# A new merged step order for the attention and router stage, with the landing wait of the sorted rows on SyncE

### What is the reference?

```python
x = x + L0_xattn(layernorm(x), ctx);  x = x + L0_attn(layernorm(x));  x = x + L0_ffn(layernorm(x))
x = x + L1_xattn(ctx, layernorm(x))
x = x + L1_attn(layernorm(x))     # 16 heads of 64, 32 tokens per sequence, softmax, output projection
x = x + L1_ffn(layernorm(x))      # router over 8 experts, top 2, expert MLPs, plus a shared gated MLP
```

### What was edited?

The strings of the stage "second" are replaced, and the step in which GpSimd waits for the scatter's landing and then frees the row buffer moves to SyncE, behind its load of the next tile.

```diff
--- before.py
+++ after.py
@@ -193,11 +193,11 @@
         sync=("ooo"),
     ),
     "second": dict(
-        tensor=("ooyyyoyoyyyyyoyoyo"),
-        scalar=("ooyooyooooyy"),
-        vector=("yyyyooyoyoooooyyoooyooyooooyyoooyyooyoooooooo"),
-        gpsimd=("yoooo"),
-        sync=("o"),
+        tensor=("oyyyoyyyyoyyooyooy"),
+        scalar=("yooooyooooyy"),
+        vector=("yyyyyyooyooyooooyyoyooyoooooyoyoooooyoooooooo"),
+        gpsimd=("yooo"),
+        sync=("oo"),
     ),
     "third": dict(
         tensor=("yooyo"),
@@ -1119,6 +1119,9 @@
                 if not (isinstance(t[0], int) and t[0] == TRIPS - 1):
                     load_x(sp, following(t))
                 yield
+                sp.wait_ge(s[f"xs_out{lane}"], total(t, 32, 32))
+                sp.sem_inc(s[f"xs_free{lane}"], 1)
+                yield
 
             def transpose_x(pe, t, n):
                 pe.wait_ge(*at(t, f"xn{n}"))
@@ -1452,9 +1455,6 @@
                 for k in range(2):
                     pool.indirect_dma_start(sorted_rows, bass.IndirectOffsetOnAxis(ap=pair_u[:, k:k + 1], axis=0), xs[:, k, :], None).then_inc(
                         s[f"xs_out{lane}"], 16)
-                yield
-                pool.wait_ge(s[f"xs_out{lane}"], total(t, 32, 32))
-                pool.sem_inc(s[f"xs_free{lane}"], 1)
                 yield
 
             return dict(tensor=(tensor1, tensor2), scalar=(scalar1, scalar2), vector=(vector1, vector2), gpsimd=(gpsimd1, gpsimd2),
```

### Where does the old version spend its time?

The page is one execution under the profiler, slowest core; times in us unless marked ns, Lnnn a source line. Parts: engine busy times, 40 slices in busy tenths (PEclk is TensorE's granted clock), DMA queues, the critical chain, the costliest instruction groups (busy, mean ns, idle before and its releaser), DMA issues.

```text
span 2936.3 us, 94094 instructions
## 1 busy us (share of the span) xinstructions
PE 2370.1 (81%) x35446; PEld 1816.4 (62%) x35479; DVE 1759.2 (60%) x4744; ACT 1198.2 (41%) x3016; POOL 491.7 (17%) x614
## 2 busy tenths in 40 slices
PE   2788888888888888888888878888888888758882
PEld 1566666666666666666666656666666666646661
DVE  4566666666666666666666656655556665445555
ACT  1446555555655555555555542222222222112220
POOL 2111111111111111111111111111111111112220
PEclk9899999999999999999999989999999999889996
DMA  5011111111111111111111140000000000112226
GB/s 194 28 48 52 48 52 43 54 38 48 52 48 52 48 52 34 48 52 48 52 48 52 36 173 17 16 13 16 16 16 16 14 16 13 67 55 67 68 68 193
DMA packets 86060, 152.29 MB, mean 52 GB/s; under 512 B 11224, under 2 KB 39904, under 8 KB 84576
## 3 DMA queue, kind: packets, MB, share of 16 engines
q1 hardware_dynamic: 73136, 117.81, 13.0%
q0 software_dynamic: 6528, 17.87, 1.6%
q10 hardware_dynamic: 6192, 13.38, 1.2%
HBM read 120.40 MB, written 28.62 MB: 51 GB/s over the span
## 4 chain that ended last, share of the span: by engine, by line
issue 50%; PE 25%; DVE 9%; POOL 7%; ACT 4%; DMA 2%; DVEq 2%; SPq 0%; POOLq 0%; ACTq 0%
PE ps L385 16%; POOL mem L469 3%; PE ps L1509 3%; PE ps L1194 2%; POOL x L1066 2%; POOL rstd L1060 2%; PE ps L1146 1%; DVEq L1487 1%; DVE mem L1378 1%; DVE mem L1557 1%; DMA y_tok<-mem 1%; DVE mem L1408 1%; DVE mem L1409 1%; DVE mem L1412 1%; DVE mem L1352 1%
## 5 line engine op out<-in xcount | busy, mean ns | idle before, releaser
L792 ACT ACTIVATE mem<-ps 128x512 f32<-128x512 f32 (+6 forms) x800 | 433.0, 559 | 545.7 <-PE ps L385 265.1
L385 PE MATMUL ps<-mem 128*128 128x256 f16 (+1 forms) x4224 | 554.6, 289 | 124.1 <-DVE mem L1378 79.7
L385 PEld LDWEIGHTS ps<-mem 128*128 128x128 f16 x4224 | 419.4, 103 | 232.3 <-DVE mem L1378 83.2
L385 PE MATMUL ps<-xt,mem 128*128 128x128 f16 x4608 | 281.7, 220 | 29.0 <-DVE xt L1333 29.0
L385 PEld LDWEIGHTS ps<-xt,mem 128*128 128x128 f16 x4608 | 262.5, 98 | 42.3 <-DVE xt L1333 38.8
L842 ACT ACTIVATE mem<-ps,neg_max 128x257 f32<-128x257 f32 x512 | 236.9, 476 | 37.0 <-DVE neg_max L1029 34.1
L469 POOL TENSOR_TENSOR mem<-mem 128x514 f16<-128x514 f32 x136 | 159.6, 1186 | 502.1 <-ACT mem L464 502.1
L1060 POOL TENSOR_TENSOR rstd<-var_eps,neg_half 128x1 f32<-128x1 f32 x128 | 70.1, 548 | 860.5 <-DVE var_eps L896 860.5
L1029 DVE TENSOR_REDUCE neg_max<-ps 128x2 f32<-128x514 f32 x256 | 176.4, 689 | 60.9 <-PE ps L686 60.9
L1509 PE MATMUL ps<-mem 128*128 x576 | 156.6, 396 | 33.7 <-ACT mem L1535 33.1
L686 PE MATMUL ps<-mem 64*128 64x257 f16 x1536 | 133.6, 290 | 49.8 <-ACT mem L842 45.2
(11 more groups left out here) (252 smaller groups left out, 4226.2 us busy)
## 6 DMA issues: line engine op xcount, KB each, us to landing
mem<-in_ctx_t SPq DMA_DIRECT2D x136, 257.0 KB, 3.4
mem<-in_ctx_n SPq DMA_DIRECT2D x136, 256.0 KB, 3.3
mem<-x_sorted SPq DMA_DIRECT2D x74, 128.5 KB, 2.1
mem<-y_pairs SPq DMA_DIRECT2D x32, 256.0 KB, 3.9
mem<-in_experts ACTq DMA_DIRECT2D x7, 768.0 KB, 8.6
x<-in_x_tok SPq DMA_DIRECT2D x34, 128.0 KB, 2.4
x_mid<-x SPq DMA_DIRECT2D x32, 128.0 KB, 1.7
x<-x_mid SPq DMA_DIRECT2D x32, 128.0 KB, 2.0
```

Source lines behind the costliest of these rows:

```text
L385: last = pe.matmul(dst, a, b, start=i == 0 and j == 0, stop=i == n - 1 and j == 2)
L792: act.activation(dst, src, ACT.Copy).then_inc(*did(done))
```

### What were the times without the change?

| | |
|---|---|
| median of 3 runs | 2940.49 us (2937.81 to 2944.34) |
| the profiled execution's own time, span | 2938.52 us, 2936.3 us |
| one half trip of "second" (start of `z_ps` to the next, 2108.21 to 2133.68) | 25.47 us |
| busy in 1800 to 2100 us: TensorE, VectorE, ScalarE, GpSimd | 248.6, 180.3, 73.1, 45.7 us |
| granted TensorE clock in 1800 to 2100 us | 0.94 of full speed |

### What did the forecast say?

TensorE was taken to set the pace over 31 half trips. Its wait changes, -2.5 - 0.3 + 0.8 + 0.9 + 1.7 = +0.6 us per half trip, gave +19 us, so 2960 us, range 2930 to 2985.

### Faster or slower?

The kernel needs nearly the same time, 0.5% more.

The new order takes 2955.35 us (median of 6 runs, 2954.09 to 2957.19) against 2939.15 us before (6 runs): 16.2 us slower, a ratio of 1.005 with a 95% interval of 1.0037 to 1.0063. The profiled execution took 2955.8 us (span 2953.5 us). Lines behind the changed place stand three higher in the new program, as L1415 for L1412.

The account below looks back on a forecast made before the run.

Parts of the forecast that it names:

- The removed wait: TensorE's wait for the subtraction at L1378, its largest idle time in the changed stage: claimed to go, -2.5 us per half trip.
- The small wait among the scores: Small waits of TensorE among the scores: claimed to shrink by about 0.3 us per half trip.
- The wait for the copied probabilities: TensorE ahead of `o5_ps`: probability transposes (0.66 us) come last, so it waits for ScalarE's copy, about 0.8 us idle.
- The wait for the normalised rows: TensorE behind `o5_ps`: the transpose of `xn5` waits for GpSimd's second scatter, `rstd` and `xn5`, some 0.9 us.
- The wait ahead of the shared MLP's last projection: TensorE ahead of `z_ps`: VectorE's longer stretch from the score maximum was estimated to add 1.7 us idle per half trip.
- Seven small router steps: VectorE, from score maximum to `z_ps`: steps moved into that 6.2 us stretch, an estimated 1.3 us more.
- a score step less on TensorE: TensorE, during VectorE's stretch to `z_ps`: claimed to have one score step less to do; no separate size given.
- The prediction's way to the other side: `xn5` ready in time and router steps hiding, halving the third wait: -1.1 us, about 2905 us; only one: some 2932 us.
- The sum: TensorE's idle-time changes per half trip, removed and new waits added up: +0.6 us, times 31 +19 us.

### Why the prediction held in its time and not in its reason

The forecast of 2960 us (2930 to 2985), slower, held: 2955.35 us. Its reason, that TensorE would wait 0.6 us longer in each half trip, did not, so the time was met by luck.

- **Main cause.** The change makes the kernel 16 us slower because TensorE's clock is granted at 0.89 instead of 0.93 of full speed in the changed stage; the same matmuls take 24.5 us longer over 29 half trips, and idle time falls by 9.1 us. With unread matmuls put into TensorE's waits the clock was 1.00 in both orders, and they took 2891.5 us (new) and 2895.1 us (old): the difference against the new order vanished, and in the changed stage a half trip of the new order was then some 0.3 us the shorter one (23.9 against 24.2 us). The forecast had no term for the clock.
- **The removed wait** (2.5 us for the low parts of the attention output) went as forecast, filled by the transposes of the normalised rows and two query/key blocks. The small wait among the scores gave 0.4 us where 0.3 us was forecast.
- **The wait for the copied probabilities** ahead of the attention output was forecast at 0.8 us and measured 0.88 us (25.4 us over 29). The scheduling argument, that a transpose put last has nothing behind it to hide ScalarE's copy, was right.
- **The wait for the normalised rows** was forecast at 0.9 us and measured 1.0 us. GpSimd's second scatter sets it. With the landing wait put back on GpSimd it was 3.0 us and the kernel took 3006.2 us; with that wait moved in the old order alone, 2940.2 us against 2940.1 us, nothing changed, as there the transposes stood behind a projection.
- **The wait ahead of the shared MLP's last projection** was the mis-sized term: 1.7 us forecast, 1.0 us measured. Seven small router steps were counted in full (1.3 us) into VectorE's stretch from the score maximum; most ran while it would have waited for ScalarE's exponentials, and the stretch grew from 6.2 to 6.5 us only. The rest of the forecast wait was laid to a score step less on TensorE; no score step left that stretch, but the four transposes of the probabilities did (0.66 us), and TensorE's work there shrank from 6.1 to 5.5 us. The prediction's way to the other side, some 2932 us if the router steps hide and half of this wait appears, thus nearly had its condition (1.0 us for 0.85 us); its time did not come, as slower matmuls (24.5 us over 29 half trips) outweighed the idle time saved (9.1 us).
- **The sum** of the listed waits therefore stayed: 117.4 us before and 116.1 us after, about 0 for the +0.6 us forecast. Two errors of opposite sign, 0.7 us too much in one wait and about 0.8 us of slower matmuls left out, met near the right time. That is luck, not a sum that worked.
- **Where the slow clock falls.** In the old order one wait of 2.5 us, and behind it the output projection at 4.1 to 5.3 us for 2.78 in 28 of 31 half trips. In the first three a wait of 2.2 to 2.5 us cost no clock: the projection took 2.79 us, the granted clock was 1.00 and a half trip 24.0 to 24.2 us, where 25.6 us is the mean; why, stays open. In the new order four waits within 8 us, with only small work between (the shared MLP's last projection 1.48 us, four transposes 0.60, the 32-column matmuls of the attention output 1.68, two transposes 0.44), and behind them the query/key blocks at 4.2 to 5.3 us for 2.85, then the output projection, at 3.21 us in about every third half trip. That the waits together pull the clock down is shown by filling them; which of them does most, and whether the small work between adds to it, was not tried apart. The Trainium skill, "TensorE: Matmul & The Clock Gate", section "What's actually happening", says that half speed is the default and that activity lifts it, with 1.2 and 2.4 GHz as the levels; the trace agrees, 48 equal matmuls taking 5.30 us in one place and 2.84 us in another, and extra matmuls bringing the granted clock from 0.89 to 1.00. Its section "A second HAM failure mode: psum-queue depth-cycling" tells of another kernel, in which short idle times between groups of matmuls make the clock swing; the trace agrees here too, with no listed wait above 1.1 us and a clock of 0.89.

### What carries over to other kernels?

When an order is changed on an engine whose clock follows its activity, add up two things: the waits, and what the work behind them costs at the lower clock. Here four short waits close together, with small matmuls between, cost more than one longer wait and two short ones of the same sum; at the full clock the same order was the shorter one, so an order can lose by the clock what it gains in waits. Where a wait of TensorE cannot be removed, unread matmuls that end before its semaphore comes are a cheap trial of what the clock costs: here they took 45 to 64 us off a kernel of 2940 to 2955 us.

### What did the runs show of the hardware that was not expected?

The clock fell without any long pause: the longest listed wait of TensorE in the new stage is 1.1 us, and the granted clock is 0.89, lower than the 0.93 of the order with a 2.5 us wait. The 27 extra matmuls of a half trip, 3.6 us of TensorE's time by their rows, fitted into the waits (0.2 us was left of three of the four) and returned 2.1 us (64 us over 31). A wait of 2.5 us did not always cost clock: in three half trips of the old order it stood beside a granted clock of 1.00. VectorE's small router steps of 0.06 to 0.23 us fit almost wholly into a 0.7 us wait for ScalarE.
